# Macaron block on one core: front part three sequences ahead, triangular masks, loops written out

### What does this kernel compute?

```python
# x: 16 sequences x 256 tokens x 128; 16 heads of 8; 8 experts, F = 512, top-1 routing
x = x + 0.5 * ffn(layernorm(x))
x = x + attn(layernorm(x))      # causal, ALiBi bias, softmax, @ Wo.T
x = x + 0.5 * ffn(layernorm(x))

# ffn: probs = softmax(x @ Wr); e = argmax; p = max
#      out = p * (gelu(x @ W1[e] + b1[e]) @ W2[e] + b2[e])
# attn: scores = q k / sqrt(8) - slope * (i - j), -inf for j > i; softmax; @ v
```

### What does the change do?

The q/k front part runs three sequences ahead instead of two, and the stacked rows of sequences 0, 1 and 2 are all written and read by SyncE between the tile stores of the first expert stage (sequence 1 was Pool's). The six maxima units of a sequence are split over two steps (units 0 to 2 two steps ahead, 3 to 5 one ahead), and the four attends are spread over the step. Expert tile loads run eight tiles ahead instead of four. All counted loops are written out, and the `alone` increments are gone. A causal mask is two 64x64 triangles for each half, whose off-diagonal corner comes from two more rows of the stacked q and k.

```diff
-        xs = [carve(D) for r in range(4)]
+        xs = [carve(D) for r in range(XR)]
+XR = 8
-KM = SPLIT + 6
-KE = SPLIT + 9
+KM = SPLIT + 8
+KE = KM + 3
...
         def steps(eng, step):
-            for c in range(4):
+            for c in range(NB):
                 step((0, c))
-            with eng.Fori(1, 3) as m:
-                for c in range(4):
-                    step((m, c))
-            for c in range(12, NB):
-                step((0, c))
...
+                def load(t):
+                    g = group(t)
+                    need(sp, e["xT"], t - XR + 1)
...
+                for t in range(NS):
+                    if t + XR < NS:
+                        load(t + XR)
+                    store(t)
+                    if f == 0:
+                        if t in AHEAD_WRITE:      # (29, 32, 36)
+                            stack_write(sp, (0, AHEAD_WRITE.index(t)))
+                        if t in AHEAD_READ:       # (31, 34, 38)
+                            stack_read(sp, (0, AHEAD_READ.index(t)))
...
             def sp_step(B):
-                if has(B, 2):
-                    stack_write(sp, nxt(B, 2))
-                    stack_read(sp, nxt(B, 2))
+                if has(B, 3):
+                    stack_write(sp, nxt(B, 3))
                 if has(B, 1):
                     max_rows(nxt(B, 1))
+                if has(B, 3):
+                    stack_read(sp, nxt(B, 3))
...
+            def triangle(tile, mask, hh, n):
+                rows = slice(64 * hh, 64 * hh + 64)
+                pe.matmul(tile, ident_b[rows, rows], mask[rows, :].rearrange("p (o k) -> p o k", o=1).to_broadcast([64, n, 64]),
+                          start=True, stop=False, skip_group_check=True)
...
                 for hh in range(2):
-                    pe.matmul(v[:, hh, :, 0:128], ident_b, mask_k.rearrange("p (o k) -> p o k", o=1).to_broadcast([P, n, P]),
-                              start=True, stop=False, skip_group_check=True)
+                    for c in range(2):
+                        triangle(v[64 * c:64 * c + 64, hh, :, 64 * c:64 * c + 64], mask_k, hh, n)
...
-            low((0, 0))
-            low((0, 1))
-            stack_write(pool, (0, 1))
-            stack_read(pool, (0, 1))
+            low((0, 0))
+            low((0, 1))
+            for t in range(ROWS_SOON, GT[0][0]):
+                gather(0, t, got_y[5])
+                if t == ROWS_SOON + 3:
+                    low((0, 2))
+            power((0, 3))
...
             def pe_step(B):                       # the order after
+                turn_x(B+3); maxima(B+1, 3); turn_back(B-2, 1); project_qk(B+3)
+                scores(B, 0); maxima(B+1, 4); turn_o(B-2)
+                scores(B, 1); attend(B-1, 0); maxima(B+1, 5); project_o(B-2)
+                scores(B, 2); attend(B-1, 1); maxima(B+2, 0); project_v(B)
+                scores(B, 3); turn_m(B+1); maxima(B+2, 1); turn_back(B-1, 0)
+                scores(B, 4); attend(B-1, 2); r_turn(B-3); maxima(B+2, 2)
+                scores(B, 5); r_logits(B-3); attend(B-1, 3)
```

More of the change, by code:

```diff
@@ L102, in build @@
         ones_b = cb_sb[:, 256:384]
-        mask_q = cb_sb[:, 384:512]
-        mask_k = cb_sb[:, 512:640]
+        mask_q = cb_sb[:, 384:448]
+        mask_k = cb_sb[:, 448:512]
         xh_all = sb("xh_all", [P, NT, D])
@@ L183, in build @@
         pC = psum("pC", [P, 512])
-        pMT = pB[0:48, 0:128].bitcast(BF16)
-        pMT_early = pC[0:48, 0:128].bitcast(BF16)
+        pMT = pA[0:48, 0:128].bitcast(BF16)
         ROWS_SOON = 6
         ROWS = GT[0][1] // 4
+        LATE_ROWS = {6: 1, 8: 2, 11: 3, 13: 4}
         EARLY = 24
+        AHEAD_WRITE = (29, 32, 36)
+        AHEAD_READ = (31, 34, 38)
+        AHEAD_MAXIMA = {37: ((0, 0),), 38: ((0, 1),), 39: ((0, 2),), 40: ((0, 3),), 41: ((0, 4),), 42: ((0, 5),),
+                        43: ((1, 0),), 44: ((1, 1),), 45: ((1, 2),)}
         names = """load_w load_e load_c zeroed attn_vones
@@ L213, in build @@
             e["scattered"] = [sem(f"scattered{f}_{g}") for g in range(2)]
-            e["load"] = [sem(f"ld{f}_{r}") for r in range(4)]
+            e["load"] = [sem(f"ld{f}_{r}") for r in range(XR)]
             e["store"] = [sem(f"sto{f}_{r}") for r in range(4)]
@@ L364, in group, with store @@
                     return 0 if t < NSG[f][0] else 1
[L366 to L375, removed]
-                    sp.wait_ge(e["y"], t + 1)
[L377 to L395, removed]
+                def load(t):
+                    g = group(t)
+                    need(sp, e["xT"], t - XR + 1)
+                    if t == NSG[f][0]:
+                        sp.wait_ge(e["scattered"][1], 16 * GT[f][1])
+                    sp.dma_start(xs[t % XR], slot_x[g][(t - NSG[f][0] * g) * P:(t - NSG[f][0] * g + 1) * P, :]).then_inc(e["load"][t % XR], 16)
+                def store(t):
+                    g = group(t)
+                    sp.wait_ge(e["y"], t + 1)
+                    sp.dma_start(slot_y[g][(t - NSG[f][0] * g) * P:(t - NSG[f][0] * g + 1) * P, :], ys[t % 4]).then_inc(e["store"][t % 4], 16)
                 if f == 1:
@@ L399, in experts @@
                 sp.wait_ge(e["scattered"][0], 16 * GT[f][0])
-                for t in range(4):
-                    load(0, 0, t)
+                for t in range(XR):
+                    load(t)
                 if f == 0:
                     clear(1)
[L404 to L422, removed]
+                for t in range(NS):
[7 more added lines that the diff above has]
+                            stack_read(sp, (0, AHEAD_READ.index(t)))
             def max_rows(B):
@@ L504, in _ @@
             stored(0, 0)
-            for t in range(GT[0][0]):
-                gather(0, t, got_y[0 if t < ROWS_SOON else 5])
+            for t in range(ROWS_SOON):
+                gather(0, t, got_y[0])
             def power(B):
@@ L546, in pool_step @@
                         gather(0, t, got_y[1 + B[1]])
-                if has(B, 2):
-                    low(nxt(B, 2))
                 if has(B, 3):
-                    power(nxt(B, 3))
+                    low(nxt(B, 3))
+                if has(B, 4):
+                    power(nxt(B, 4))
                 if has(B, -2):
@@ L603, in tiles_between @@
                 def tiles_between(t0, t1):
-                    with act.Fori(t0 // 4, t1 // 4) as m:
-                        for c in range(4):
-                            gelu(m, c)
+                    for t in range(t0, t1):
+                        gelu(0, t)
                 return gelu, tiles_between
@@ L670, in _ @@
             tiles_between(4, EARLY)
-            b0, b1 = (0, 0), (0, 1)
+            b0, b1, b2 = (0, 0), (0, 1), (0, 2)
             for t in range(EARLY, NS):
                 gelu(0, t)
+                if t == 27:
+                    copy_x(b0, pC)
                 if t == 28:
-                    copy_x(b0, pC)
-                if t == 29:
                     high(b0)
                     copy_x(b1, pC)
+                if t == 29:
+                    second(b0)
+                    copy_x(b2, pC)
                 if t == 30:
-                    second(b0)
+                    high(b1)
                 if t == 31:
-                    high(b1)
-                if t == 32:
                     second(b1)
-                if t == 43:
-                    copy_m(b0, pMT_early)
+                if t == 34:
+                    high(b2)
+                if t == 35:
+                    second(b2)
+                if t == 44:
+                    copy_m(b0)
             def r_keep(B):
@@ L700, in act_step @@
                     exp_logits(2)
-                if has(B, 2):
-                    copy_x(nxt(B, 2))
-                    high(nxt(B, 2))
+                if has(B, 3):
+                    copy_x(nxt(B, 3))
+                    high(nxt(B, 3))
                 if has(B, -3):
                     r_keep(nxt(B, -3))
[L706 to L709, removed]
+                exps(B, 0)
+                if has(B, 3):
+                    second(nxt(B, 3))
                 if has(B, -2):
                     copy_o(nxt(B, -2))
[L712 to L717, removed]
+                exps(B, 1)
+                exps(B, 2)
                 if has(B, -1):
                     copy_pv(nxt(B, -1), 0)
+                copy_v(B)
+                exps(B, 3)
                 if has(B, 1):
                     copy_m(nxt(B, 1))
-                if has(B, 0):
-                    exps(B, 5)
+                exps(B, 4)
                 if has(B, -3):
                     r_copy(nxt(B, -3))
+                exps(B, 5)
                 if has(B, -1):
@@ L797, in turn @@
                     t = 4 * m + c
-                    pe.wait_ge(e["load"][c % 4], 16 * m + 16 * (c // 4 + 1))
+                    pe.wait_ge(e["load"][t % XR], 16 * (t // XR + 1))
                     need(pe, e["xTc"], t)
-                    pe.transpose(pB[:, 0:P], xs[c % 4], ident_f).then_inc(e["xT"], 1)
```

(159 more changed lines are left out.)

77 lines of the change are left out of this document (19 added, 58 removed).

### What does the profiler show before the change?

One profiled execution on the slowest core, in us unless ns is written; L12 is line 12 of the kernel. 1 busy time (PEld: TensorE's weight loads), 2 busy tenths in 40 slices (PEclk: granted clock), 3 DMA queues, 4 the chain that ended last, 5 costly groups with the idle time before them and its releaser, 6 DMA issues.

```text
span 705.7 us, 15198 instructions
## 1 busy us (share of the span) xinstructions
PE 517.7 (73%) x4612; PEld 367.8 (52%) x4613; DVE 361.3 (51%) x1065; ACT 283.1 (40%) x642; POOL 199.9 (28%) x229
## 2 busy tenths in 40 slices
PE   3546299496985879898989889988767948953940
PEld 3445299385852434444444444443336948943840
DVE  5724144172754566576766777767414633512511
ACT  1112155163362455454545555553334724511520
POOL 4526501424033332111111111113350060077123
PEclk9998599698997999999999999997779987975985
DMA  9731122226213332221332222222011111221142
GB/s 315 269 142 52 50 64 75 52 63 184 70 43 109 104 100 79 80 83 61 93 93 90 78 81 82 85 82 74 26 38 31 50 61 56 67 69 47 56 120 74
DMA packets 72385, 60.82 MB, mean 86 GB/s; under 512 B 8184, under 2 KB 64376, under 8 KB 72080
## 3 DMA queue, kind: packets, MB, share of 16 engines
q1 hardware_dynamic: 67504, 50.23, 23.1%
q0 software_dynamic: 4832, 9.97, 4.9%
HBM read 31.33 MB, written 28.84 MB: 85 GB/s over the span
## 4 chain that ended last, share of the span: by engine, by line
PE 40%; another core or an unknown queue 12%; DMA 12%; issue 12%; DVE 10%; SPq 7%; POOL 5%; ACT 2%; DVEq 1%; POOLq 0%; ACTq 0%
PE pM L821 11%; PE pE L808 9%; DMA ks<-stack_k 7%; SPq L317 3%; SPq L328 3%; PE pM L900 3%; PE pM L904 2%; DMA stack_k<-parts 2%; POOL xh_all L493 2%; DVE nmax L1349 2%; PE pO L945 2%; PE pB L800 2%; POOL parts L521 1%; PE pA L870 1%
## 5 line engine op out<-in xcount | busy, mean ns | idle before, releaser
L599 ACT ACTIVATE region<-pE,region 128x128 f32<-128x128 f32 x368 | 104.5, 369 | 171.3 <-PE pE L808 91.5
L1349 DVE TENSOR_REDUCE nmax<-pM 128x2 f32<-128x512 f32 (+1 forms) x180 | 116.0, 686 | 90.0 <-PE pM L904 82.1
L821 PE MATMUL pM<-w_sb,region 128*128 x736 | 108.2, 294 | 47.0 <-ACT region L599 22.7
L655 ACT ACTIVATE region<-pE 128x1024 f32<-128x1024 f32 x93 | 95.2, 1023 | 77.1 <-PE pE L929 61.0
L821 PEld LDWEIGHTS pM<-w_sb,region 128*128 128x128 f32 x736 | 97.6, 207 | 49.4 <-issue 49.1
L808 PE MATMUL pE<-region 128*128 128x128 f32 x736 | 106.8, 292 | 0.0
L493 POOL DMA_INDIRECT xh_all<-slot_y,slot_i x64 | 61.3, 957 | 145.1 <-DMA slot_y<-region 127.2
L808 PEld LDWEIGHTS pE<-region 128*128 128x128 f32 x736 | 98.7, 208 | 0.5
L1250 DVE TENSOR_TENSOR region<-pM,region 128x128 f32<-128x128 f32 x92 | 26.6, 290 | 102.2 <-PE pM L821 52.8
L481 POOL DMA_INDIRECT slot_x<-xh_all,slot_i x64 | 62.7, 979 | 54.7 <-DVE slot_i L1215 36.5
L900 PE MATMUL pM<-cb_sb 128*128 128x256 bf16 (+1 forms) x180 | 50.3, 337 | 35.1 <-DMA ks<-stack_k 23.1
(11 more groups left out here) (146 smaller groups left out, 597.0 us busy)
## 6 DMA issues: line engine op xcount, KB each, us to landing
region<-slot_x SPq DMA_DIRECT2D x92, 64.0 KB
slot_y<-region SPq DMA_DIRECT2D x92, 64.0 KB
qs<-stack_q SPq DMA_DIRECT2D x30, 192.0 KB
ks<-stack_k SPq DMA_DIRECT2D x30, 192.0 KB
slot_x<-region SPq DMA_DIRECT2D x2, 1728.0 KB, 8.9
stack_q<-parts SPq DMA_DIRECT2D x15, 192.0 KB, 2.1
stack_k<-parts SPq DMA_DIRECT2D x15, 192.0 KB, 2.2
w_sb<-in_w1b SPq DMA_DIRECT2D x1, 2576.0 KB
```

The costliest lines, as they stand in the source:

```text
L599: i = nc.scalar.activation(hT[c % 2][:, k, :], pE[:, (c % 2) * 512 + k * P:(c % 2) * 512 + (k + 1) * P], ACT.Gelu, bias=w1_st[c % 4][:, F ...
L655: nc.scalar.activation(dst, score_banks(B, u).rearrange("p (a b t) -> p a b t", a=2, t=w), ACT.Exp).then_inc(s["e_sb"], 1)
L821: i = pe.matmul(pM[c % 2][:, 0:D], hT[c % 2][:, k, :], w2_sb[:, bass.ds(x, 1), k, :].rearrange("p o d -> p (o d)"), start=(k == 0), stop=( ...
L1349: V.tensor_reduce(nmax[r][:, blk, hh, g0:g0 + n], banks[u % 2].rearrange("p (n w) -> p n w", w=w), AX.X, ALU.max, negate=True).then_inc(s[ ...
```

### How fast was the old version?

| what | value |
|---|---|
| median of three runs | 704.99 us (701.99 to 706.71) |
| the profiled execution's own time | 707.58 us |
| its span | 705.7 us |
| TensorE matmul busy | 517.7 us (73%) |
| VectorE busy | 361.3 us (51%) |
| ScalarE busy | 283.1 us (40%) |
| Pool busy | 199.9 us (28%) |
| mean granted TensorE clock, share of full | 0.885 |
| instructions | 15198 |
| chain that ended last, by engine | PE 40%; unknown queue 12%; DMA 12%; issue 12%; DVE 10%; SyncE's queue 7% |

### What was predicted before the run?

It took TensorE to bound the attention steps, transfers and Pool's order the joints, and late code the loop ends. 705 - 40 (loops) - 16 (keys) - 7 (loads) - 36 (steps) = 606 us; forecast 605, range 568 to 645.

### Faster or slower?

The edit saved 9.1% of the run time.

The changed kernel takes 644.97 us (median of 10 runs, 638.26 to 649.65) against 706.65 us for the kernel before in the same comparison: a ratio of 0.9093, 95% interval 0.9049 to 0.9137. The ratio is taken over the fast runs alone; three of the ten of the changed kernel, at 647.87 us and above, were in a slower state. The forecast of 605 us was 40 us too low, and the time lies at the upper end of its range, 568 to 645 us.

What follows compares the result with a forecast made beforehand.

Steps and rivals of the forecast that it cites:

- The attention steps: 15 attention steps, taken as bound by TensorE at 20 us each: 36 us gained from triangular masks and the keys' wait.
- the keys' wait: TensorE's wait for the keys' rows ahead of the mask lines, 8.5 us in seven steps: 1.2 us a step gained.
- the triangles: Attention masks on half the array's rows and columns, so pairs may overlap: 1.2 us a step; small units gain little.
- the 40 us of the loops: Where counted loops end: writing them out gives back about 40 us of 48 us of gaps.
- the unknown queue's gaps, 48 us: Chain waits at 129, 493, 574, 621 and 632 us, taken for code behind a loop arriving late; together 48 us.
- The evidence offered: Support for the loop term: straight code elsewhere shows no such gap; no size of its own.
- The front of attention: Joints between stages, bound by transfers and Pool's order: 16 us from earlier keys and 7 us from earlier tile loads.
- a step 0 that no longer waits for keys: Start of attention: keys asked for inside the expert stage let step 0 begin without the wait, about 16 us.
- a late tile load: Tile load 6.61 us late at 166 us; loads eight ahead hide it, about 7 us.
- The way to a slower time: Sixteen steps and expert tiles: fetching longer straight code stalls some 5 us a step, about 720 us; chance of slower 0.03.

### Why was the prediction right in direction and 40 us too low?

**The main cause of the gain is that the keys' trip no longer closes a circle.** In the old order the keys of one sequence had to land before its maxima, and the projection that starts the next sequence's trip stood right behind those maxima, so that a step lasted one trip, 19.8 us. Three sequences ahead, and with the maxima that need the keys later in TensorE's order, the trip has room and the step is 15.58 us. This stretch gives 47 of the 68 us between the two profiled executions; some 13 of the 47, 1.02 us a step, go to the triangular masks, which saved nothing measurable in the old order. Two pairs of runs show it from both sides. With 1 us more of transfers ahead of the reading back, the kernel with the old order went from 704.3 to 727.1 us, and the one with the new order kept its step of 15.58 us. With triangular masks alone, the old order took 708.1 us, no less than the 704.3 without them: TensorE saved busy time and waited for the keys instead.

**The attention steps were put at 36 us and gave 47 over 13 of the 15 steps.** The prediction took TensorE for what bounds a step, where the keys' trip did, and added 1.2 us a step of the keys' wait to 1.2 us of the triangles. The triangles were sized nearly right: with full masks in the new order the step is 16.60 us, so they are worth 1.02 us. The wait was the mis-sized term. The trace gave 8.5 us of it ahead of the mask lines in seven steps, but a circle is not priced by the wait that it shows. Breaking it, with the new spread of the maxima and attends, took the step with the masks as they were to 16.60 us, from 19.80 in the kernel before and 19.34 with only its loops written out: 2.7 to 3.2 us. How much of this is the spread alone was not measured.

A part of this was TensorE's clock. In the old order TensorE was busy for 5.40 of the 8 us from 360 to 368, while it lacked keys, and from 368 to 374 us the granted clock was 0.72, part of the time at the lower level of 1.2 GHz. There the projection took 1.71 us, against 0.86 us in the step before, where the clock was 1.00 (2.4 GHz). After the change the granted clock is 1.00 from 280 to 320 us. The waiting thus lengthened the next trip. But it is the smaller part: where the old order had a clock of 1.00, from 409 to 466 us, its steps still took 18.6 to 19.5 us, with 16.95 us of TensorE's work in them.

**The step of the prediction that failed is the 40 us of the loops.** It took the unknown queue's gaps, 48 us, for code that arrives late where a loop ends, and placed them at tile 24, step 12 and tiles 40 to 44. With the loops written out and nothing else changed, the kernel took 704.28 us, a ratio of 1.0006. The changed kernel, without loops, still puts 96 us of its chain down to the unknown queue. The gaps belong to Pool's bursts of indirect transfers, which stood beside them in the trace all along. With one burst of 20 gathers held back until all tiles were stored, the seven tiles that had run beside it took 13.3 us instead of 38.8. For the other bursts this is inferred: every unknown wait of over 4 us in the chain, before and after, begins within one.

The trace before the change already spoke against the loops. Only the gap at tile 24 lay where a loop ends. The one at 574 us lies at tile 13 of the last stage, just behind the beginning of its loop. The one at 493 us lies in step 14, whose exponentials begin at 490.22 us (those of step 12 at 449.15), and those at 621 and 632 us at tiles 31 and 32 of the last stage, in the middle of its loop (tile 40 begins at 666.28 us); no instruction packet moved from 600 to 670 us. The evidence offered, that straight code elsewhere shows no gap, does not hold either: the chain waits 6.48 us for the unknown queue at 34.64 us, in straight code and beside Pool's first burst, and its longest wait, 17.16 us at 67.73 us, beside Pool's second burst, lay ahead of the rows that the prediction used.

The Trainium skill, "Runtime: NRT & Kernel Launch", section "Instruction fetch mechanics", says that a taken branch to code outside the current window makes the engine wait for a fetch, and that this is one reason why kernels prefer full unrolling. Here unrolling all loops changed nothing, by the ratio of 1.0006; these loops' branches cost too little to be seen.

**The front of attention was put at 23 us and gave 18, but not in the parts that were named.** The prediction had 16 us for a step 0 that no longer waits for keys, from a reading that attention began near 222 us, and 7 us for a late tile load. Sequence 0's exponentials began at 204.6 us, and before and after they start 4 to 5 us behind the last bias addition of the first expert stage, so nothing was won at that joint; sequence 1's follow 4.5 us sooner. The other 14 us were won inside the expert stage. Of them 8.6 us lie between tiles 20 and 25, which took 24.9 us and now take 16.3. There Pool issued 12 gathers in a burst; the change issues 6 there and the other 6 later, in smaller groups with Pool's other work between them. With the loops alone written out, and the 12 still in one burst, the same tiles took 23.8 us. That is a term the prediction did not have; it was not tested alone. Some 5 us lie from tile 31 on, where the load had come 6.61 us late and no longer does. Keys that SyncE asks for inside the expert stage and loads eight tiles ahead were not separated.

**That the time lies inside the range, at its edge, is partly luck.** The 40 us of the loops were worth nothing; 11 us more than expected in the attention steps and 8.6 us beside a smaller burst of Pool's, which the sum did not contain, made up for half of them.

**The way to a slower time did not come about.** Longer straight code was feared to stall at every stretch. The steps of the changed kernel are 15.6 us each from sequence 5 to 12, without a gap, though the instruction queues carried 70 packets instead of 49.

**The triangles.** The Trainium skill, "TensorEngine Tiling (Array Packing)", section "Theoretical Speedup", gives up to 2x for a small dimension of 64 or less. The chain agrees for the large units, where two full masks took 0.43 us and four triangles 0.23 us, a ratio of 1.9; for the small ones it was 0.22 and 0.18 us, and what is saved there is little, as the prediction said.

### What carries over to other kernels?

When the input of a stage starts its trip behind the work that needs the previous trip, the step is the length of the trip, and neither less work nor a shorter visible wait tells its price: look in the chain for a turn that repeats, and lift the start of the trip one step earlier before anything else is trimmed. Trim the busy engine only after that; the same triangles were worth nothing measurable in the old order and 1 us a step in the new. An unknown releaser should be set beside what every other engine does in the same microseconds, in several places, before a cause is named from its place in the code.

### What did the runs show of the hardware that was not expected?

While Pool issued 20 indirect transfers back to back, one every 1.25 us, the other engines nearly stopped, though they share no data with it: the burst of 25 us cost the expert tiles 25 us, at a DMA share of 0.25, against 0.23 in the same stretch without the burst. The trace has TensorE's matmuls recorded as started, and the engines that wait for them start up to some 20 us later (the up-projection of tile 78 at 560.34 us, its GELU at 581.91). Whether the matmuls themselves end late or only their signals do can't be read, since the profile models the matmuls' ends. A burst with pauses was not tried alone; where the changed kernel issues 6 gathers with pauses from 151 to 164 us, its chain shows an unknown wait of 1.27 us. In this kernel 128 such transfers run, most of them beside tiles or steps. The waits of the unknown queue in the chain, 96 us, are only a rough size of what they still cost: in the burst that was held back the chain named 21.3 us, the tiles lost 25.5, and the same gathers cost more behind the tiles than they had beside them.
